# Splitting W1 of layers 2 and 3 in the second part, and a hand-over with dot products by TensorE and the first group's chain placed earlier

### What is the reference?

```python
h = relu(layernorm(x))
x = x + gat_8_heads(h, adj, W_proj, W_att, b_att)          # first part
h = relu(layernorm(x))
y = h
for l in range(3):                                        # second part
    si = y @ attn_w[l, :256]; sj = y @ attn_w[l, 256:]    # the "dots"
    scores = leaky_relu(si[:, :, None] + sj[:, None, :] + attn_b[l], 0.2)
    attn = softmax(where(adj + eye > 0, scores, -inf))
    n = layernorm(y + attn @ y) * g1[l] + beta1[l]
    ff = gelu(n @ W1[l] + b1[l]) @ W2[l] + b2[l]          # W1: 256 x 1024, W2: 1024 x 256
    y = layernorm(n + ff) * g2[l] + beta2[l]
return x + y
```

### What does the change do?

Only W1 of layer 0 is loaded and split in the head (steps 6 to 9, one piece each). The other two layers are loaded in steps 48 to 63 in sixteen pieces and split during the first eight slots of the second part, one piece a slot: high by ScalarE after chunk 1, low by GpSimd at the slot's end, in place (`w1_lo` lies over `w1_raw`). W2 has its own buffer from the start and is loaded by DMAs that ScalarE issues; its first 8 steps of splitting are written out now (HEAD 24). In the hand-over the dots of groups 0 and 1 are made by TensorE from turned x (eight transposes, two copies by ScalarE, eight matmuls of two columns), the first group's chain starts one to three draining steps sooner in other banks, and its last steps move from `before()` into steps NT + 6 to NT + 8 with fewer waits ahead of them.

```diff
-        w1_hi, w1_lo = (sb(n, [P, L, KD, F], F32R) for n in ("w1_hi", "w1_lo"))
+        w1_hi = sb("w1_hi", [P, L, KD, F], F32R)
...
         attn, attn_T = in_raw(3328, TP, 2, N), in_raw(3584, TP, P)
         dots = in_raw(3840, D)
+        x_T = in_raw(5120, KD, TOK)
...
         with first:
+            w1_raw = sb("w1_raw", [P, L, KD, F], where=first)
             wcat = sb("wcat", [P, KD, WC], where=first)
             batt_row = sb("batt_row", [P, H], where=first)
-            s_w1 = [sem(f"w1_loaded{l}") for l in range(L)]
-            s_w2, s_ready = sem("w2_loaded"), sem("w2_seen")
+            s_w1, s_w2, s_w2late = sem("w1_loaded"), sem("w2_loaded"), sem("w2_later_loaded")
+            s_w1late = sem("w1_later_loaded")
+            s_attc = sem("attention_columns_loaded")
...
             q_res, q_mean, q_act = sem("q_res"), sem("q_mean"), sem("q_act")
-            HEAD, LAG = 16, 10
-            W1_PARTS = {6: (0, 1), 7: (2, 3), 8: (4, 5), 9: (6, 7), 10: (8, 9), 11: (10,), 12: (11,)}
-            assert W2P * (NT - HEAD) == L * CF * D
+            HEAD, W2_AT, LAG = 24, 16, 10
+            W1_PARTS = {6: (0,), 7: (1,), 8: (2,), 9: (3,)}
+            assert W2P * (NT - W2_AT) == L * CF * D
...
+            def w1_piece(w, n):
+                return w.rearrange("l (c p) f -> p l c f", p=P)[:, 1 + n // 8, n // 4 % 2, n % 4 * (F // 4):(n % 4 + 1) * (F // 4)]
             def splits_w2(tau):
-                return not isinstance(tau, int)
+                return not isinstance(tau, int) or tau >= W2_AT and tau < NT
...
+                return raw[:].rearrange("p l f -> p (l f)").rearrange("p (n d) -> p n d", d=W2P)[:, tau - W2_AT, :]
             def w2_part(w, tau):
-                return w.rearrange("p l c d -> p (l c d)").rearrange("p (n d) -> p n d", d=W2P)[:, tau - HEAD, :]
+                return w.rearrange("p l c d -> p (l c d)").rearrange("p (n d) -> p n d", d=W2P)[:, tau - W2_AT, :]
             def counted(S):
                 return not isinstance(S, int) or 0 <= S < NT + 9
...
+                            sp.dma_start(att_col[:].rearrange("p j c -> p (j c)"), attn_w[0].rearrange("(n p) -> p n", p=P)).then_inc(s_attc, 16)
                         if tau == 12:
                             sp.dma_start(attb_row[:], row(attn_b, L)).then_inc(s_rows, 16)
...
                     step(tau, tau, tau // 4)
+                    if tau < NT:
+                        n = tau - (NT - 16)
+                        sp.dma_start(w1_raw[:, 1 + n // 8, n // 4 % 2, n % 4 * (F // 4):(n % 4 + 1) * (F // 4)],
+                                     w1_piece(w1, n)).then_inc(s_w1late, 16)
                     tail(tau)
                 for g in range((NT + LAG - 2) // 4 - 2, NG):
                     store_group(g, g % 2)
...
                         act.wait_ge(q_ld, 64)
-                        for l in range(L):
-                            act.dma_start(raw[:, l].rearrange("p (c f) -> p c f", c=KD),
-                                          w1[l].rearrange("(c p) f -> p c f", p=P)).then_inc(s_w1[l], 16)
+                        act.dma_start(w1_raw[:, 0], w1[0].rearrange("(c p) f -> p c f", p=P)).then_inc(s_w1, 16)
+                    if isinstance(tau, int) and tau == 8:
+                        act.dma_start(raw[:, 0].rearrange("p (c d) -> p c d", c=CF),
+                                      w2[0].rearrange("(c p) d -> p c d", p=P)).then_inc(s_w2, 16)
+                    if isinstance(tau, int) and 14 <= tau < 22:
+                        l, cs = 1 + (tau - 14) // 4, slice((tau - 14) % 4 * 2, (tau - 14) % 4 * 2 + 2)
+                        act.dma_start(raw[:, l].rearrange("p (c d) -> p c d", c=CF)[:, cs],
+                                      w2[l].rearrange("(c p) d -> p c d", p=P)[:, cs]).then_inc(s_w2late, 16)
                     for part in w1_parts(tau):
-                        l, q = part // 4, part % 4
-                        act.wait_ge(s_w1[l], 16)
-                        act.copy(w1_part(w1_hi, part), raw[:, l, q * W1P:(q + 1) * W1P]).then_inc(s_whi, 1)
+                        act.wait_ge(s_w1, 16)
+                        act.copy(w1_part(w1_hi, part), w1_part(w1_raw, part)).then_inc(s_whi, 1)
                     T, r = tau - 4, (t - 4)
                     if has(T):
...
                             act.wait_ge(q_zero, 1)
                         act.copy(xh[:, r % 4, :, 0:HK], bank[2 + r % 2][:, 0:D].rearrange("p (h k) -> p h k", h=H)).then_inc(q_xh, 1)
                     if splits_w2(tau):
+                        if isinstance(tau, int) and tau == W2_AT:
+                            act.wait_ge(s_w2, 16)
+                        if isinstance(tau, int) and tau == HEAD - 1:
+                            act.wait_ge(s_w2late, 16 * 8)
                         act.copy(w2_part(w2_hi, tau), raw_part(tau)).then_inc(s_whi, 1)
...
                                        bias=nmr[:, (r + 1) % 4, 1:2], scale=rstd[:, (r + 1) % 4, 1:2]).then_inc(q_act, 1)
-                    if isinstance(tau, int) and tau == HEAD - 1:
-                        act.wait_ge(s_w2, 16 * L)
-                        act.sem_inc(s_ready, 1)
...
                 def step(tau, t):
                     if splits_w2(tau):
-                        pool.wait_ge(s_whi, 4 * L + 1 + (tau - HEAD))
+                        pool.wait_ge(s_whi, 4 + 1 + (tau - W2_AT))
                         pool.tensor_tensor(w2_part(w2_lo, tau), raw_part(tau),
...
                         pool.tensor_tensor(rstd[:, r % 4, :], vare[:, r % 4, :], minus_half[:, 0:2], ALU.pow).then_inc(q_rs, 1)
-                    if w1_parts(tau) and w1_parts(tau)[-1] % 4 == 3:
-                        l = w1_parts(tau)[-1] // 4
-                        pool.wait_ge(s_wlo, 4 * (l + 1))
-                        pool.dma_start(raw[:, l].rearrange("p (c d) -> p c d", c=CF),
-                                       w2[l].rearrange("(c p) d -> p c d", p=P)).then_inc(s_w2, 16)
                     T, r = tau - 8, (t - 8)
...
                     for part in w1_parts(tau):
-                        l, q = part // 4, part % 4
                         dve.wait_ge(s_whi, part + 1)
-                        dve.tensor_tensor(w1_part(w1_lo, part), raw[:, l, q * W1P:(q + 1) * W1P],
+                        dve.tensor_tensor(w1_part(w1_lo, part), w1_part(w1_raw, part),
                                           w1_part(w1_hi, part).bitcast(F32), ALU.subtract).then_inc(s_wlo, 1)
                 steps(dve, step, tail)
         with second:
...
             nT_hi, nT_lo = (sb(n, [P, 2, KD, TOK], F32R, where=second) for n in ("nT_hi", "nT_lo"))
+            HRING = 3
+            hid_hi, hid_lo = (sb(n, [P, HRING, TOK], F32R, where=second) for n in ("hid_hi", "hid_lo"))
             c1_row, g2_row, beta2_row = (sb(n, [P, L, D], where=second) for n in ("c1_row", "g2_row", "beta2_row"))
             x_fin = sb("x_fin", [P, 2, TG, D], where=second)
-            HRING = 3
-            hid_hi, hid_lo = (sb(n, [P, HRING, TOK], F32R, where=second) for n in ("hid_hi", "hid_lo"))
...
             AGG = NT_B = (bank[6], bank[7])
             BEHIND = 2
+            def agg_banks(V):
+                return AGG if V else (bank[2], bank[3])
+            def spread_bank(V):
+                return SPREAD if V else bank[0]
+            def attn_bank(V):
+                return ATT_T[:, 0:TP * P] if V else bank[0][:, TG * N:TG * N + TP * P]
+            def x_banks(V):
+                return (bank[1], bank[4]) if V else (bank[0], bank[1])
+            def dots_bank(V):
+                return (bank[1] if V else bank[2])[:, 0:2 * TG].rearrange("p (t j) -> p t j", j=2)
             s_in = [sem(f"group_loaded{g}") for g in range(QG)]
             s_res = [sem(f"res_loaded{i}") for i in range(2)]
...
+            def heads_over(eng):
+                eng.wait_ge(q_res, NT)
+                eng.wait_ge(q_vh, 2 * NT)
+                eng.wait_ge(q_ag, NT)
             def layer_group(s):
...
                         sp.wait_ge(q_res, NT - XR + TG * (g + 1))
                         load(0, g)
+                    if tau == NT + 1:
+                        sp.wait_ge(s_w2lo, NT - W2_AT)
+                        exchange(0, 0)
                     if tau == NT + 4:
-                        sp.wait_ge(s_w2lo, NT - HEAD)
-                        exchange(0, 0)
                         exchange(0, 1)
                 def before():
...
                     l, g = layer_group(s)
                     at_least(pe, s_split, CF * U + c - 2)
+                    if c == 0 and U in (QG, 2 * QG):
+                        pe.wait_ge(s_llo, U)
                     for k in range(KD):
                         if c == 0:
...
                     mm.then_inc(s_ff, 1)
+                def turn_x(V):
+                    pe.wait_ge(s_in[V], 32)
+                    for k in range(KD):
+                        for t in range(TG):
```

(158 more changed lines are left out.)

### Where does the old version spend its time?

The page is one execution under the profiler, slowest core; times in us unless marked ns, Lnnn a source line. Parts: engine busy times, 40 slices in busy tenths (PEclk is TensorE's granted clock), DMA queues, the critical chain, the costliest instruction groups (busy, mean ns, idle before and its releaser), DMA issues.

```text
span 1513.2 us, 35107 instructions
## 1 busy us (share of the span) xinstructions
PE 1464.8 (97%) x11264; PEld 1242.7 (82%) x11264; DVE 1366.1 (90%) x4311; ACT 1161.8 (77%) x2042; POOL 904.2 (60%) x1006
## 2 busy tenths in 40 slices
PE   6899999499999999999999999999999999999997
PEld 3677777388888888888888888888888888888886
DVE  7999999898989899989898999898989998989864
ACT  5788888468787878787777777777777777777784
POOL 5799998336364647564645566545555665555465
PEclk9999999699999999999999999999999999999999
DMA  6543433610000112110011121100011220000001
GB/s 200 153 153 125 136 126 115 175 38 15 8 15 24 34 35 78 48 32 8 15 26 32 39 74 51 28 8 15 26 32 49 64 64 15 9 15 8 15 29 56
DMA packets 70891, 82.78 MB, mean 55 GB/s; under 512 B 29281, under 2 KB 54113, under 8 KB 70753
## 3 DMA queue, kind: packets, MB, share of 16 engines
q1 hardware_dynamic: 69120, 74.76, 17.0%
q0 software_dynamic: 816, 3.15, 0.6%
q10 hardware_dynamic: 816, 3.15, 0.5%
HBM read 38.95 MB, written 25.17 MB: 42 GB/s over the span
## 4 chain that ended last, share of the span: by engine, by line
PE 93%; DVE 4%; issue 1%; POOL 0%; DMA 0%; ACT 0%; SPq 0%; DVEq 0%; ACTq 0%; POOLq 0%
PE bank L765 36%; PE bank L789 36%; PE bank L357 3%; PE bank L746 3%; PE bank L347 3%; PE bank L755 3%; PE bank L315 2%; PE bank L345 2%; PE bank L332 2%; PE bank L325 1%; PE bank L342 1%; PE bank L734 1%; DVE w_lo L575 0%; PE bank L726 0%; DVE shifted L552 0%
## 5 line engine op out<-in xcount | busy, mean ns | idle before, releaser
L789 PE MATMUL bank<-w_hi,hid_hi 128*128 128x256 f32 x1528 | 428.1, 280 | 1.3 <-DVE hid_lo L1028 1.3
L789 PE MATMUL bank<-w_hi,hid_lo 128*128 128x256 f32 x1528 | 427.2, 280 | 0.0
L789 PE MATMUL bank<-w_lo,hid_hi 128*128 128x256 f32 x1528 | 426.7, 279 | 0.0
L844 ACT ACTIVATE bank<-bank,b_col 128x512 f32<-128x512 f32 x384 | 251.8, 656 | 196.1 <-PE bank L765 195.2
L765 PE MATMUL bank<-nT_hi,w_hi 128*128 128x512 f32 x768 | 317.3, 413 | 1.6 <-DVE nT_lo L1157 1.6
L1028 DVE TENSOR_TENSOR hid_lo<-bank,hid_hi 128x512 fp32r<-128x512 f32 x384 | 259.5, 683 | 60.7 <-ACT hid_hi L849 58.8
L765 PE MATMUL bank<-nT_hi,w_lo 128*128 128x512 f32 x768 | 304.6, 397 | 0.0
L765 PE MATMUL bank<-nT_lo,w_hi 128*128 128x512 f32 x768 | 304.0, 396 | 0.0
L789 PEld LDWEIGHTS bank<-w_hi,hid_hi 128*128 128x128 f32 x1528 | 286.7, 188 | 15.2 <-DVE hid_lo L1028 1.7
L789 PEld LDWEIGHTS bank<-w_lo,hid_hi 128*128 128x128 f32 x1528 | 286.3, 187 | 13.1
L789 PEld LDWEIGHTS bank<-w_hi,hid_lo 128*128 128x128 f32 x1528 | 287.1, 188 | 0.0
(11 more groups left out here) (137 smaller groups left out, 3127.3 us busy)
## 6 DMA issues: line engine op xcount, KB each, us to landing
raw_weights<-xin SPq DMA_DIRECT2D x96, 128.0 KB, 2.3
xin<-in_x_dram SPq DMA_DIRECT2D x16, 512.0 KB, 4.0
first_block_out<-x_res SPq DMA_DIRECT2D x16, 512.0 KB, 2.7
second_block_in<-x_act SPq DMA_DIRECT2D x16, 512.0 KB, 3.7
xin<-second_block_in SPq DMA_DIRECT2D x16, 512.0 KB, 3.9
x_fin<-first_block_out SPq DMA_DIRECT2D x16, 512.0 KB, 4.0
out_dram<-x_fin SPq DMA_DIRECT2D x15, 512.0 KB, 2.9
xh_other<-xh SPq DMA_DIRECT2D x128, 33.0 KB, 2.1
```

Source lines behind the costliest of these rows:

```text
L789: mm = pe.matmul(FF[t // 2][:, (t % 2) * D:(t % 2 + 1) * D], a[:, r, t * P:(t + 1) * P], w[:, l, c, :], start=(c == 0 and t % 2 == 0 and p ...
L844: act.activation(h[:], h[:], ACT.Gelu, bias=b1_col[:, l, c:c + 1]).then_inc(s_gelu, 1)
```

### How long did it take before?

| what | value |
|---|---|
| profiled execution, time / span | 1514.97 / 1513.2 us |
| busy share PE, DVE, ACT, POOL | 97%, 90%, 77%, 60% |
| 32 to 40 us (W1 splits): busy PE, DVE, ACT, POOL | 7.12, 8.00, 6.13, 5.01 us of 8 |
| 40 to 48 us (W1 splits) | 4.94, 6.86, 5.60, 6.90 us of 8 |
| 120 to 200 us (steady first part) | 80.00, 76.58, 70.97, 72.47 us of 80 |
| 275 to 300 us (hand-over), busy PE / DVE, granted clock | 9.57 / 21.62 us of 25, 0.50 |
| 600 to 700 us (second part), busy PE | 100.00 us of 100 |

### Faster or slower?

Run time stayed within half a per cent, down by 0.21%.

The changed kernel takes 1511.08 us, median of 20 runs (lowest 1509.97), against 1513.83 us before (20 runs, 1513.2 to 1515.29). The ratio is 0.9979 with a 95% interval of 0.9973 to 0.9986: 2.75 us faster, where 13.8 were forecast. One run of the 20 took 7986 us and moves neither the median nor the ratio. The profiled execution took 1512.01 us, its span is 1510.2 us (1513.2 before).

A forecast was written before the change was run, and what follows sets the result against it. VectorE was taken to bound the head, one chain through all engines, mostly VectorE, the hand-over, and TensorE the second part. 1513.8 - 5.5 (head) - 8 (hand-over), with 0 for the second part, gave 1500.3 us; range 1494 to 1506.5.

The forecast's parts named there:

- The second part: 0 us: Second part: eight ScalarE copies and eight GpSimd subtractions, one a slot, find room, so TensorE should not wait: 0 us.
- The other side: Second part: later splits delay gelu or normalization, TensorE waits up to 2.1 us in eight slots, 16.6 us; slower 0.02.
- a spell of the low clock at the slot's start: Start of slot 0: TensorE was expected to have the same spell at granted clock 0.50 as before.
- The head: First part while W1 is split, bounded by VectorE: fewer pieces and GpSimd DMA issues there, a gain of 5.5 us.
- the piece: Head: each of eight W1 pieces leaving VectorE takes about 0.6 us off the chain, 4.9 us.
- The gap between 5.15 us a step and the steady 3.85: Head: six steps with W1 pieces run longer than steady steps, an excess of 7.8 us.
- The hand-over: Between the parts, one chain, mostly VectorE: residual 8 to 9 us sooner, perhaps 1 us lost after; gain 8 us.
- The twelve dot products of 0.58 us: Hand-over: these leave VectorE ahead of the first residual, about 6.5 us.
- 1 us had been put down: Hand-over, residual to first hidden matmul: scores of group 1 just ahead of VectorE's split may cost 1 us.

### Why was the prediction wrong?

The main cause of the outcome is that a gain of the forecast size was there and was given back in the second part. The first hidden matmul started 12.3 us sooner (287.49 in place of 299.79 us), against a forecast of 13.5 us for head and hand-over together. Of that 12.2 us were lost again by slot 9, and the 2.75 us that were measured come from a third thing, where the operands lie in SBUF. With two of GpSimd's operations issued elsewhere in its order and all else of the change kept, the kernel took 1500.04 us, 14.8 less than the kernel before on the same chip. That this is near the 1500 us forecast is in part luck: the places are in it too, and they weren't foreseen.

- **"The second part: 0 us", the step that failed.** It was argued from room: GpSimd is busy 60% of the time, so one subtraction a slot of 25 us, put at 1.47 us, should fit. It took 1.29 us: it fits in time and stands in the wrong place. At the slot's end it moved the base operations of the next slot onto VectorE's dot products, which took 1.32, 1.39 and 1.55 us in place of 0.70, 1.39 and 0.41; VectorE began the next slot 1.6 us late, and through the scale and the normalization of y a slot took 26.0 us in place of 25.06. With the subtraction put in an idle gap the kernel took 1503.95 us and not 1511.08, while ScalarE's copy stayed where it was: the term put at 0 was 7.1 us. The other side had been named, too, with a chance of 0.02 for slower: a wait in every slot for the later splits, taken as 2.1 us each and 16.6 in all (its two durations, 0.588 and 1.467 us, make 16.4). It was 1.0 us in seven slots against the kernel before, 1.1 against the kernel with the subtraction in the gap.
- **The stop in slot 0, not foreseen.** The chain was summed to the first hidden matmul and no further; only a spell of the low clock at the slot's start was expected, and it came (0.50 until 290 us, 0.74 to 295, then 1.00; before, 0.50 until 305). GpSimd waits in its program order for bias rows that are loaded behind the first part's last store. Slot 0 moved forward by 12.3 us and these rows by 3.5, for that store itself was issued only 2.9 us sooner: the new hand-over stretches the first part's last steps. With the head as before and the new hand-over kept it was issued 4.8 us later than before. So the slack of 3.1 us that GpSimd had before was used up, and the second group's scale ran 6.7 us after its input was there. TensorE stood for 2.1 and 2.8 us, and the granted clock fell to 0.84 and 0.72 behind that; the slot took 34.0 us in place of 28.0. With this scale issued ahead of the wait for the rows the kernel took 1506.85 us, so 4.2 us are shown to come from that order. About 1.4 us of the slot's loss stayed, beside a wait of 2.0 us for `hid_lo` (1.3 before); their cause is open.
- **The head: right in mechanism, too small.** Forecast 5.5 us, measured 8.1 from tile 0 to tile 8. The mis-sized term was the piece, taken as 0.6 us, the time of VectorE's subtraction; with all twelve pieces back in the head it was 7.3 us for eight, 0.9 each. A piece also brings a copy on ScalarE and a wait between the two; how the 0.9 divides isn't shown. The gap between 5.15 us a step and the steady 3.85 had said 7.8 us. Another 1.55 us, there at tile 0 already, are due neither to the pieces nor for sure to the change: five traces of kernels with this same head have tile 0 between 18.55 and 20.17 us, the kernel before at 20.10.
- **The hand-over: 8 us forecast, 2.7 measured.** The residual came 14.2 us sooner, of which 9.65 are the head's, so 4.5 and not 8 to 9. (The twelve dot products of 0.58 us had been put at 6.5 us; they make 7.0.) Single traces scatter here: from tile 61 to the first gelu it took 39.4 us before and 34.8 to 37.0 in the five traces with both the new head and the new hand-over, 2.5 to 4.7 less. VectorE's work did leave, but it had been laid beside TensorE's, and now VectorE waits for it: 1.66 us for the dots, 1.59 for the spread, 1.09 for the aggregation, 4.3 together, at a granted clock of 0.50 to 0.84 in stretches of 5 us between 260 and 285 us. From the residual to the first hidden matmul it takes 12.9 and not 11.0 us, for the spread of group 1, 2.15 us of waiting, stands ahead of the split; here 1 us had been put down.
- **The operands' places, not foreseen, 3 us.** From slot 13 on the changed kernel takes 24.94 us a slot, save for two or three around each start of a lap of twelve, and the one before 25.06, with TensorE busy throughout in both. The kernel before with only its tensors moved to the changed kernel's places took 1509.22 us against 1514.81, 5.6 us less, so the whole of the measured gain can be had without the change. By these two differences the rest of the change cost about 2.8 us as it stood, and with GpSimd's two operations moved it gains about 9 (14.8 - 5.6); both are estimates that take the effects to add up.

### What carries over to other kernels?

Free time on an engine is no room: ask what its instructions are pushed onto, above all which two-input instructions of VectorE run at that moment, and put the added work into a gap that the timeline shows. When a stage is moved forward, follow each in-order engine through the next stage and compare how far its inputs have moved too; a load behind an old barrier doesn't come along, and all that stands behind its wait comes late. Work laid between the last steps of the stage before can push that barrier back. After a change that moves tensors, time the old program with the new places before the gain is credited to the change.

### What did the runs show of the hardware?

- Where operands lie in SBUF changed the pace of fp32r matmuls that nothing holds up. Twelve output matmuls of 256 columns with their weight loads take 1.42 us from first start to first start of the next group before (1067.38 to 1068.80) and 1.41 after (1066.02 to 1067.43), at a granted clock of 1.00; over a slot it is 0.12 us, and some 5 us over the kernel (1.41 and 1.42 us differ by the last digit of a row; the slots are the sharper measure). The run moved W2, the low part of W1, the ring of hidden activations and all that is placed behind them together; which of them does it, and why, stays open.
- The length of TensorE's stops alone did not decide the granted clock. In slot 0 it read 0.84 from 305 to 312 us, with stops of 2.1 and 2.8 us in that stretch, and 0.72 from 312 to 320 us. With the second group's scale issued first, stops of 1.0 and 2.0 us, the second ending 7.5 us after the first, left it at 1.00 from 300 to 320 us. With the first group's base held back as well there was one stop of 2.1 us, and it read 0.79 from 312 to 320 us.
